# Scores of two blocks issued together at every fourth position instead of one block's at every second

## The diff under test

A block v had its scores at position LATE0 + 2v, its maximum one position later and its exponential two later. Now blocks 2k and 2k + 1 both have their scores at LATE0 + 4k and both maxima one position later; the exponentials come two and three positions later. The transposing DMA and the value products stay at their positions. The row's least value is taken one position later against the last block's scores, which themselves stand two positions earlier. The tables by position become lists, since two blocks now share a position.

```diff
--- before.py
+++ after.py
@@ -63,7 +63,7 @@
 
 
 def unit_at(v):
-    return LATE0 + 2 * v
+    return LATE0 + 4 * (v // 2)
 
 
 def values_at(v):
@@ -180,13 +180,13 @@
 Q_LOAD = by_position((64 * n - 46, n) for n in range(3, NW))
 Q_STORE = by_position((Q_AT[i] + 3, i) for i in range(30))
 SUMS = [by_position((sums_at(hu, step), hu) for hu in range(NT2)) for step in range(6)]
-UNIT = {unit_at(v): v for v in range(NU)}
-UNIT_MAX = {unit_at(v) + 1: v for v in range(NU)}
-UNIT_EXP = {unit_at(v) + 2: v for v in range(NU)}
+UNIT = by_position((unit_at(v), v) for v in range(NU))
+UNIT_MAX = by_position((unit_at(v) + 1, v) for v in range(NU))
+UNIT_EXP = by_position((unit_at(v) + 2 + v % 2, v) for v in range(NU))
 UNIT_PV = {values_at(v): v for v in range(NU)}
 QD_LOAD = by_position((max(LATE0 - 6, unit_at(8 * m) - 14), m) for m in range(NU // 8))
-TURN = by_position((unit_at(2 * r + 1) + 3, r) for r in range(NU // 2))
-ROW_LEAST = by_position((unit_at(4 * i + 3) + 2, i) for i in range(NROW))
+TURN = by_position((unit_at(2 * r + 1) + 5, r) for r in range(NU // 2))
+ROW_LEAST = by_position((unit_at(4 * i + 3) + 3, i) for i in range(NROW))
 ROW_WEIGHT = by_position((unit_at(4 * i + 3) + 4, i) for i in range(NROW))
 ROW_COPY = by_position((values_at(4 * i + 3) + 1, i) for i in range(NROW))
 ROW_JOIN = by_position((values_at(4 * i + 3) + 2, i) for i in range(NROW))
@@ -429,8 +429,7 @@
         for g in range(FIRST, POS):
             if g % 2 == 0 and g < 64 * NW:
                 slots.append((g, ("s1", g // 2)))
-            if g in UNIT:
-                slots.append((g, ("unit", UNIT[g])))
+            slots += [(g, ("unit", v)) for v in UNIT.get(g, [])]
             slots += [(g, e) for e in MISC.get(g, [])]
         slot_bank, slot_before = {}, {}
         held = {0: None, 2: None}
@@ -849,8 +848,7 @@
                         m = pe.matmul(bank(6)[:, (v % 4) * 65:(v % 4 + 1) * 65], pt[(v // 2) % 3][:, o:o + 128],
                                       latV[:, (v % 4) * 8 + i, LR:2 * LR + 1], start=(i == 0), stop=(i == 7))
                     m.then_inc(*p_block.up(v))
-                if g in UNIT:
-                    v = UNIT[g]
+                for v in UNIT.get(g, []):
                     e = ("unit", v)
                     b = slot_bank[e]
                     pe.wait_ge(*slot_free(slot_before[e]))
@@ -1047,8 +1045,8 @@
                     *v_y2.up((tc, n)))
 
             for g in range(FIRST, POS):
-                if g in UNIT_MAX:
-                    block_max(UNIT_MAX[g])
+                for v in UNIT_MAX.get(g, []):
+                    block_max(v)
                 for i in ROW_LEAST.get(g, []):
                     row_least(i)
                 for i in ROW_INVERSE.get(g, []):
@@ -1210,8 +1208,8 @@
 
             for g in range(FIRST, POS):
                 g2 = g - LAG
-                if g in UNIT_EXP:
-                    block_exp(UNIT_EXP[g])
+                for v in UNIT_EXP.get(g, []):
+                    block_exp(v)
                 for i in ROW_COPY.get(g, []):
                     row_copy(i)
                 for i in ROW_WEIGHT.get(g, []):
```

## The computation

```python
xn = _layernorm(x)                       # x: (8, 4096, 1024), one of the 8 per core
q = (xn @ Wq.T)                          # 8 heads of 256
kv_latent = xn @ Wkv_down.T              # 64 wide
scores = jnp.einsum('bqhd,bkhd->bhqk', q, k) * scale   # k, v from kv_latent
attn = jax.nn.softmax(scores, axis=-1)
out = jnp.einsum('bhqk,bkhd->bqhd', attn, v) @ Wo.T
gate = silu(_bitlinear(xn, w_gate)); up = _bitlinear(xn, w_up)
x = x + out + _bitlinear(gate * up, w_down)            # inner width 4096
```

## Where the time went without the edit

| what | value |
|---|---|
| time, median of 3 runs | 2862.06 us (2852.98 to 2927.17) |
| the profiled execution's time | 2849.48 us |
| span of its slowest core | 2847.9 us (cores: 2819.2 to 2847.9) |
| TensorE matmul busy | 2506.8 us (88%) |
| VectorE busy | 2065.4 us (73%) |
| ScalarE busy | 1670.9 us (59%) |
| GpSimd busy | 941.6 us (33%) |
| one-pass scores, first and last start | 830.2 and 2723.0 us |
| 1600 to 2000 us: TensorE, VectorE, ScalarE busy | 368.43, 296.55, 224.47 us |
| granted TensorE clock, 1600 to 2000 us | 0.98 |

### Profiler output for the unedited kernel

The page is one execution under the profiler, slowest core; times in us unless marked ns, Lnnn a source line. Parts: engine busy times, 40 slices in busy tenths (PEclk is TensorE's granted clock), DMA queues, the critical chain, the costliest instruction groups (busy, mean ns, idle before and its releaser), DMA issues.

```text
span 2847.9 us, 54496 instructions; the slowest of 8 cores (2819.2 to 2847.9 us)
## 1 busy us (share of the span) xinstructions
PE 2506.8 (88%) x15822; PEld 1070.3 (38%) x15942; DVE 2065.4 (73%) x2864; ACT 1670.9 (59%) x2453; POOL 941.6 (33%) x1313
## 2 busy tenths in 40 slices
PE   4698888988838999999999889999998999999998
PEld 2233222222213444444444444444444444444443
DVE  6755899888547777777777777777777777777753
ACT  4366888788725556555555555555555565555531
POOL 6211067666762223222222222222222222222220
PEclk9699999899969999999999999999999999999999
DMA  9444777666558777887777677777786777787732
GB/s 234 104 74 109 206 185 211 189 192 182 149 140 133 137 138 132 142 144 151 149 142 139 131 132 144 139 146 151 140 151 130 141 140 138 146 151 151 136 80 71
DMA packets 933950, 412.67 MB, mean 145 GB/s; under 512 B 887680, under 2 KB 888832, under 8 KB 929568
## 3 DMA queue, kind: packets, MB, share of 16 engines
q1 hardware_dynamic: 901168, 306.53, 56.4%
q0 software_dynamic: 32496, 102.64, 13.2%
HBM read 180.52 MB, written 24.82 MB: 72 GB/s over the span
## 4 chain that ended last, share of the span: by engine, by line
PE 48%; DVE 19%; issue 16%; ACT 8%; DMA 4%; POOL 4%; DVEq 1%; ACTq 0%; SPq 0%; POOLq 0%; another core or an unknown queue 0%
PE psF L799 12%; PE psF L764 8%; PE psF L775 8%; DVE smf L957 7%; PE psF L863 4%; PE psF L823 4%; DVE smf L899 3%; PE psF L849 3%; PE psF L836 3%; ACT stg L1199 2%; PE psF L687 2%; PE psF L662 2%; ACT ptb L1172 2%; DVE stg L1011 2%; ACT stg L1205 2%
## 5 line engine op out<-in xcount | busy, mean ns | idle before, releaser
L1172 ACT ACTIVATE ptb<-psF,smf 128x1024 bf16<-128x1024 f32 x640 | 710.5, 1112 | 755.3 <-DVE smf L957 750.6
L957 DVE TENSOR_REDUCE smf<-psF 128x1 f32<-128x1024 f32 x640 | 778.9, 1218 | 174.4 <-PE psF L863 172.8
L775 PE MATMUL psF<-w,xr 128*128 128x512 fp8e4 x2048 | 532.5, 382 | 25.4 <-DVE stg L1000 24.9
L899 DVE TENSOR_REDUCE smf<-psF 128x2 f32<-128x1024 f32 x384 | 457.4, 1219 | 122.0 <-PE psF L687 117.7
L799 PE MATMUL psF<-w,stg 128*128 128x512 fp8e4 x1984 | 505.5, 390 | 33.1 <-DVE stg L1000 32.8
L764 PE MATMUL psF<-w,xr 128*128 128x512 fp8e4 x2048 | 533.2, 382 | 0.0
L1223 ACT ACTIVATE ptb<-psF 128x512 bf16<-128x512 f32 x768 | 418.1, 606 | 131.7 <-PE psF L823 122.1
L1377 POOL TENSOR_TENSOR osb<-osb,smf 128x260 f32<-128x260 f32 x160 | 98.9, 618 | 728.8 <-ACT osb L1186 725.5
L1000 DVE SCALAR_TENSOR_TENSOR stg<-stg,psF 128x512 f32<-128x512 f32 x256 | 175.3, 685 | 220.4 <-ACT stg L1199 219.4
L823 PE MATMUL psF<-tb,lat_b 65*128 65x512 bf16 (+1 forms) x747 | 294.6, 398 | 44.6 <-ACT ptb L1223 42.4
L863 PE MATMUL psF<-lat_b,qd_b 64*128 64x512 bf16 x1280 | 253.4, 391 | 61.8 <-ACT ptb L1172 53.0
(11 more groups left out here) (109 smaller groups left out, 2183.1 us busy)
## 6 DMA issues: line engine op xcount, KB each, us to landing
stg<-WdT SPq DMA_DIRECT2D x64, 512.0 KB, 4.8
xr<-x POOLq DMA_DIRECT2D x33, 512.0 KB, 4.6
stg<-x SPq DMA_DIRECT2D x32, 512.0 KB, 7.1
stg<-WgT SPq DMA_DIRECT2D x32, 512.0 KB, 5.2
stg<-WgT POOLq DMA_DIRECT2D x16, 1024.0 KB, 7.8
stg<-WuT SPq DMA_DIRECT2D x32, 512.0 KB, 5.3
stg<-WuT POOLq DMA_DIRECT2D x16, 1024.0 KB, 6.9
stg<-x POOLq DMA_DIRECT2D x31, 512.0 KB, 6.2
```

The source lines that it names most:

```text
L775: m = pe.matmul(fbank(up_use(u)), xqT[tc % 2][:, dc * 128:(dc + 1) * 128], wu8[:, dc * NI + isl * 512: dc * NI + (isl + 1) * 512], start=( ...
L899: ve.tensor_reduce(mx[n % 2].rearrange("pp (x c) -> pp c x", c=8)[:, c, j * 2: j * 2 + 2], bank(slot_bank["s1", k1], 2).rearrange("pp (h k ...
L957: ve.tensor_reduce(negu[:, v % 32:v % 32 + 1], bank(slot_bank["unit", v], 2), axis=AX.X, op=ALU.max, negate=True).then_inc(*v_unit.up(v))
L1172: ac.activation(pr[r % 3][:, o:o + 1024], bank(slot_bank["unit", v], 2), AF.Exp, bias=negu[:, v % 32:v % 32 + 1]).then_inc(*a_unit.up(v))
```

## Expected

TensorE was taken as fullest in the one-pass stage, sharing the limit with the loop scores, maximum, exponential. 2862 - 61 + 37 + 10 = 2848 us, set at 2845 as the prior median exceeds its lowest run; 8 in 10 between 2795 and 2910.

## Timing with the edit

The kernel now needs 1.1% less time.

The changed kernel took 2829.75 us in the median of 4 runs, the kernel before 2860.78 us. The ratio is 0.9894 with a 95% interval of 0.986 to 0.9928: about 1.1%, some 31 us, faster.

A forecast was written before the change was run, and what follows sets the result against it.

The forecast's parts named there:

- The change of shape paid once for two blocks: TensorE, one-pass stage: switching between 128-row and 64-row products once per pair saves about 0.19 us x 320, 61 us.
- Longer waits of the scores for the exponential: Second block's maximum stands 1.22 us behind the first's on VectorE; one second block in six waits 0.7 us more, +37 us.
- The gate's multiply delayed: On VectorE two maxima back to back delay the gate's multiply, lengthening the wait at the gate bank; about +10 us.
- The way to the other side: Where VectorE lags, half of 320 second blocks wait 1.1 us: 176 less 61 us, 2975 us; slower by over 2%: 0.18.

## Review

### Why the prediction was right in sum, and where a term missed

The main cause of the measured gain: the new order of the work on the engines gives most of it, and of what the merged scores save nearly all is paid back in waits and in half-speed time. With one 128-row product put between the scores of the two blocks, so that nothing was merged, the stage kept 21 of its 29 us of gain; the merge gave the other 7.4 us, although it took 62 us out of TensorE's stream. The stage from its first score product to its last value product, in us, medians of the cores (so columns add up only nearly):

| | kernel before | changed, with one product between the blocks' scores | changed |
|---|---|---|---|
| length | 1906.7 | 1885.3 | 1877.9 |
| TensorE's listed waits, and their number | 142.7, 135 | 125.2, 97 | 160.1, 131 |
| what these waits cost beyond that (estimate) | 23.0 | 16.6 | 22.2 |
| what half speed cost (estimate) | 36.9 | 42.4 | 53.6 |
| the rest, the stream at full speed | 1705.5 | 1703.9 | 1642.3 |

A listed wait starts at the previous product's end, 0.38 us after that product's start, where the next could have started after 0.216 us; this is the third row. The fourth is half of the time in which the granted clock was 0.5 and TensorE did not wait (the clock was 0.5 for 89, 98 and 124 us). Both are worked out from the kept traces. The last row comes out alike wherever the merge is the same: in kernels with maxima or exponentials cut short it is 1710.9 and 1708.2 us without the merge, 1643.8 and 1643.9 us with it.

- **The change of shape paid once for two blocks, 61 us less.** Right in mechanism and in size. The changed kernel's stream at full speed is 62 us shorter than with a product between the blocks, and 63 us shorter than before. In kernels whose maxima and exponentials were cut short, so that TensorE hardly waited, the merge took 52 us from the stage, with 9 us more waiting. What a pair that is broken by a wait between its two blocks, one in six, loses of its 0.2 us is counted in the third row.
- **Longer waits of the scores for the exponential, 37 us more.** Near in size: 51.8 us before, 89.3 after (median of the cores). That was in part luck, as the reason given was off. It named the second maximum, 1.22 us behind the first; with maxima over 128 scores only, the wait still grew by 29 us, from 26 to 55. What moved it was ScalarE: the second block's exponential stands three positions behind its scores where the first's stands two, and with both at two the wait was 64.7 us.
- **The gate's multiply delayed, 10 us more.** This step failed, and its sign was wrong. The waits of the feed-forward products for their banks fell from 89.8 to 69.8 us, as the idle time of VectorE before the gate multiply, waiting for the tanh, fell from 219.4 to 159.3 us. Moving the second exponential one position forward, ahead of that tanh in ScalarE's order, brought the idle time back to 213.8 us and the bank waits to 100.8 us. So the later place of the second exponential frees these banks earlier. With a product between the blocks the bank waits were 59.7 us, and all the waits together 17 us shorter and 38 fewer than before, which with the third row makes 24 us; 5 us of this went to half speed. No kernel moved the exponential alone with the scores left where they were, so how much of the order's 21 us comes from its place, and how much from the earlier scores of every second block, stays open.
- **What the sum left out.** It had no term for TensorE's clock. Half speed cost about 17 us more than before. It also took two waits as fixed in size, where the saving itself made waits: merging, with all orders alike, took 62 us from the stream and added 35 us of listed waiting, 6 us that these waits cost beyond it, and 11 us of half speed. No run held the clock alone fixed, so its share is worked out and not tested.

So the sum forecast 14 to 17 us less and 31 us were measured: the right way, and half the size. In the prediction's own terms the runs gave -62, +37 and -20 us instead of -61, +37 and +10, and +17 us for the clock. The wrong sign and the missing term stood against each other, and this part of the nearness is luck. The way to the other side, most second blocks missing their time, did not come: one in six did.

The trace agrees with the Trainium skill, TensorEngine Tiling (Array Packing), section Key Properties, that changing the tiling mode drains TensorE, in so far as it shows a price: going from 128-row products to 64-row ones and back costs 0.2 us here beyond the products' own time.

### What to carry to other kernels

A gain on the fullest engine is worth its full size only where nothing paces that engine. Here 62 us of saved TensorE time gave 7.4 us, because two pairs of PSUM banks tie TensorE to a loop through VectorE and ScalarE: where its own work became shorter it waited longer, and it ran longer at half speed. Before merging work, look at who waits for the instruction behind a stalled one on an in-order engine: the place of one exponential relative to the tanh moved 31 us of TensorE's waits for one set of banks, and 25 us the other way for another. To price a change that others hide, cut the other engines' work short in both versions and compare those, or take the stage apart into waits, half speed and the rest.

### What the runs showed of the hardware

The maxima cost more than TensorE's listed waits tell. Cutting them from 1024 to 128 scores took 157 us from the kernel before, 148 us of it in the stage, while TensorE's listed waits fell by 104 us, from 142 to 38. There were 88 fewer waits, at about 0.17 us each beyond the listed time 15 us, and half speed cost about 33 us less (36.9 and 4.1 us, an estimate as above): the granted clock reads 1.00 from 1200 to 2600 us, against 0.98 before. A wait can cost more than its own length: behind one of 2.55 us the granted clock was 0.50 from 1812 to 1815 us, and products started about 0.4 us apart instead of 0.216 us.
